# Cross attention in a decoder layer: products of query and key weights made on chip, raw inputs as keys

### Which function is being tuned?

```
Q_char = char @ Wq_c.T + bq_c ;  K_sub  = sub  @ Wk_s.T + bk_s ;  V_sub  = sub  @ Wv_s.T + bv_s
Q_sub  = sub  @ Wq_s.T + bq_s ;  K_char = char @ Wk_c.T + bk_c ;  V_char = char @ Wv_c.T + bv_c
char2sub = softmax(Q_char @ K_sub.T  / 16) @ V_sub
sub2char = softmax(Q_sub  @ K_char.T / 16) @ V_char
gate = sigmoid(concat(char2sub, sub2char) @ Wg.T + bg)
x = layernorm(x1 + gate * char2sub + (1 - gate) * sub2char)
```

### What does the change do?

The scores of one direction are (x1 Wq' + bq)(c Wk' + bk)'. The changed kernel multiplies the two weight matrices once, on chip, in fp32, ahead of iteration 0 (`fold_weights`, `fold_out`, `fold_low`), so that the query side becomes x1 (Wq' Wk) + bq Wk and the key side is the raw input. Two kinds of features are made instead of four: one from x1 (emptied by VectorE), one from the context (by ScalarE). The part of a score that is constant along a row of keys is kept in the maximum: it comes from two columns added to the values (256 to 258 wide), and three small operations on GpSimd subtract it, add it again and scale the result (`cross_shift`), in place of one scaling on VectorE. ScalarE copies x1T a second time, unrounded, to serve as keys. The values come in four evacuations of 258 columns instead of two of 512. The context's raw input is loaded later, behind the scores that read the previous one.

```diff
 # TensorE
+            def fold_weights():
+                pe.wait_ge(wx_loaded, 16)
+                pe.wait_ge(later_loaded, 16 * len(LATER_LOADS))
+                for s, (q, k) in enumerate(((0, 1), (2, 3))):
+                    for m in range(DC):
+                        for c in range(DC):
+                            last = pe.matmul(bank[6 + s][:, m * D:(m + 1) * D], wx_raw[:, q, c, m * P:(m + 1) * P], wx_raw[:, k, c, :],
+                                             start=(c == 0), stop=(c == DC - 1))
+                last.then_inc(folded, 1)
...
-            def cross_values(g, j):
+            def cross_values(g, j, s):
...
-                split_product(bank[6 + j][:, 0:D], lambda a, c: cT[:, a, c, tok], lambda b, c: wxv[:, b, 0, c, :], DC)
-                split_product(bank[6 + j][:, D:2 * D], lambda a, c: x1T[:, a, c, tok], lambda b, c: wxv[:, b, 1, c, :], DC).then_inc(xv_done, 1)
+                split_product(bank[6 + j][:, 0:VW], lambda a, c: src[:, a, c, tok], lambda b, c: wxv[:, b, s, c, :], DC).then_inc(xv_done, 1)
...
-                for s, (q, k) in enumerate(((QC, KS), (QS, KC))):
+                for s, keys in enumerate((cT_raw, x1T_raw)):
                     for c in range(DC):
-                        last = pe.matmul(bank[6 + j][:, s * T:(s + 1) * T], feat[:, q, c, tok], feat[:, k, c, tok],
+                        last = pe.matmul(bank[6 + j][:, s * T:(s + 1) * T], feat[:, s, c, tok], keys[:, c, tok],
                                          start=(c == 0), stop=(c == DC - 1))
...
                     if s == 3:
-                        features(i - 1, 0)
+                        features(i - 1, 1)
                     if s == 4:
                         transpose_out(i, 0)
-                        features(i - 1, 1)
                         transpose_qk(i + 1, 0)
                     if s == 5:
                         project_v(i + 1, 0)
-                        features(i - 1, 3)
+                        cross_values(i - 1, 0, 1)
                     if s == 6:
-                        cross_values(i - 1, 1)
+                        cross_values(i - 1, 0, 0)
+                        cross_values(i - 1, 1, 0)
                         project_qk(i + 1, 1)
...
                     if s == 4:
-                        features(i - 1, 2)
+                        features(i - 1, 0)
                     if s == 5:
                         transpose_xn(i - 2, 0)
                         transpose_xn(i - 2, 1)
-                        cross_values(i - 1, 0)
+                        cross_values(i - 1, 1, 1)
 # ScalarE, x1T_out
+                act.activation(x1T_raw[:].rearrange("p c (j t) -> p j c t", j=G), bank[5][:].rearrange("p (j c t) -> p j c t", j=G, c=DC), ACT.Copy)
 # VectorE, cross_maxima
-                need(dve, xprobs_ready, n - 1)
-                need(dve, xmax_made, n + 1)
-                dve.tensor_scalar(xbias[:, j], xnmax[:, j], float(D) ** -0.5, None, ALU.mult).then_inc(xmax_ready, 1)
 # VectorE, body
                     if s == 4:
                         normalise_heads(i, 0)
-                        features_out(i - 1, 1)
                         qkT_low(i + 1, 0)
 # GpSimd
+            def cross_shift(g):
+                if not exists(g):
+                    return
+                need(pool, xv_ready, 2 * G * (g + 1))
+                need(pool, xmax_made, G * (g + 1))
+                c = values[:, :, :, D:D + 1].rearrange("p g s o -> p g (s o)")
+                pool.tensor_tensor(xshift[:], xnmax[:], c, ALU.subtract).then_inc(xshift_made, 1)
+                need(pool, xshift_made, 2 * g + 1)
+                pool.tensor_tensor(xshift[:], xshift[:], c, ALU.add).then_inc(xshift_made, 1)
+                need(pool, xprobs_ready, G * g)
+                need(pool, xshift_made, 2 * g + 2)
+                pool.tensor_tensor(xbias[:], xshift[:], xscale[:], ALU.mult).then_inc(xmax_ready, 1)
...
                 rope_products_of(i + 1, 1)
                 rope_sums(i + 1, 1)
+                cross_shift(i - 1)
                 norm1_root(i, 0)
-                split_context(i)
```

More of the change, by code:

```diff
@@ L50 @@
 PASSES = ((0, 0), (0, 1), (1, 0))
-QC, KC, KS, QS = 0, 1, 2, 3
+VW = D + 2
+XSCALE = float(D) ** -0.5
 def need(engine, semaphore, value):
@@ L75, in decoder_attention @@
         wo = sb("wo", [P, 2, DC, D], F32R)
-        wx = sb("wx", [P, 2, 4, DC, D], F32R)
-        wxv = sb("wxv", [P, 2, 2, DC, D], F32R)
+        wx = sb("wx", [P, 2, 2, DC, D], F32R)
+        wxv = sb("wxv", [P, 2, 2, DC, VW], F32R)
         wg = sb("wg", [P, 2, 2 * DC, D], F32R)
@@ L82, in decoder_attention @@
         shared = sb("shared", [P, WCOLS])
-        feat = shared[:, 0:8 * GT].rearrange("p (k c t) -> p k c t", k=4, c=DC)
-        values = shared[:, 8 * GT:8 * GT + G * 2 * D].rearrange("p (g n) -> p g n", g=G)
+        feat = shared[:, 0:4 * GT].rearrange("p (k c t) -> p k c t", k=2, c=DC)
+        values = shared[:, 4 * GT:4 * GT + G * 2 * VW].rearrange("p (g s n) -> p g s n", g=G, s=2)
         bqkv = sb("bqkv", [P, 3 * D])
         bo = sb("bo", [P, D])
-        bxv = sb("bxv", [P, 2 * D])
+        bxv = sb("bxv", [P, 2, VW])
         bg = sb("bg", [P, D])
@@ L92, in decoder_attention @@
         bx = sb("bx", [P, 4, DC])
+        folded_bias = sb("folded_bias", [P, 2, DC])
         rope_cos = sb("rope_cos", [P, 2 * H, HD // 2])
@@ L128, in decoder_attention @@
         x1T = sb("x1T", [P, 2, DC, GT], F32R)
+        x1T_raw = sb("x1T_raw", [P, DC, GT])
         xnmax = sb("xnmax", [P, 2, 2])
+        xshift = sb("xshift", [P, 2, 2])
         xbias = sb("xbias", [P, 2, 2])
+        xscale = sb("xscale", [P, 2, 2])
         xsum = sb("xsum", [P, 2, 2])
@@ L156, in decoder_attention @@
         bank = [ctx.enter_context(nc.psum_tensor(f"bank{k}", [P, 512], F32)) for k in range(8)]
-        w_loaded = [sem(f"w_loaded{k}") for k in range(6)]
+        w_loaded = [sem(f"w_loaded{k}") for k in range(5)]
+        wx_loaded = sem("wx_loaded")
         first_loaded = sem("first_loaded")
@@ L205, in decoder_attention @@
         x1T_ready = sem("x1T_ready")
+        folded = sem("folded")
+        folded_high = sem("folded_high")
+        folded_ready = sem("folded_ready")
+        fold_columns = sem("fold_columns")
+        columns_high = sem("columns_high")
+        columns_ready = sem("columns_ready")
         feat_done = sem("feat_done")
@@ L212, in decoder_attention @@
         xmax_made = sem("xmax_made")
+        xshift_made = sem("xshift_made")
         xmax_ready = sem("xmax_ready")
@@ L256, in decoder_attention @@
         block = ctx.enter_context(nc.Block())
-        W_PARTS = ((wqk, d["wqk"]), (wv, d["wv"]), (wo, d["wo"]), (wx, d["wx"]), (wxv, d["wxv"]), (wg, d["wg"]))
+        W_PARTS = ((wqk[:], d["wqk"]), (wv[:], d["wv"]), (wo[:], d["wo"]), (wxv[:, :, :, :, 0:D], d["wxv"]), (wg[:], d["wg"]))
         FIRST_LOADS = ((bqkv, "bqkv"), (rope_cos, "rope_cos"), (rope_sin, "rope_sin"))
-        LATER_LOADS = ((bo, "bo"), (bxv, "bxv"), (bg, "bg"), (nw, "nw"), (br, "br"), (bx, "bx"), (wr, "wr"))
-        N_FIXED = 7
+        LATER_LOADS = ((bo[:], "bo"), (bxv[:, :, 0:D], "bxv"), (bg[:], "bg"), (nw[:], "nw"), (br[:], "br"), (bx[:], "bx"), (wr[:], "wr"))
+        N_FIXED = 10
         FIRST_PARTS = 2
@@ L268, in weight_pieces, with part, staged @@
             for tile, src in W_PARTS:
-                cols = tile.shape
                 width = 1
-                for s in cols[2:]:
-                    width *= s
+                for n in tile.shape[2:]:
+                    width *= n
                 yield tile, src, at, width
                 at += width
[L276 to L281, removed]
+        W_STAGED = WCOLS - 4 * DC * D
+        wx_raw = shared[:, W_STAGED:WCOLS].rearrange("p (k c n) -> p k c n", k=4, c=DC)
+        def part(tile, a):
+            return tile[:, a]
+        def staged(tile, at, width):
+            piece = shared[:, at:at + width]
+            if len(tile.shape) == 4:
+                return piece.rearrange("p (c n) -> p c n", c=tile.shape[2])
+            return piece.rearrange("p (k c n) -> p k c n", k=tile.shape[2], c=tile.shape[3])
         FIRST_FULL, LAST_FULL = 3, NG - 3
@@ L327, in _ @@
             load_weights(range(1, len(W_PARTS)))
+            sp.dma_start(wx_raw, d["wx"].rearrange("p (k c n) -> p k c n", k=4, c=DC)).then_inc(wx_loaded, 16)
             for tile, name in LATER_LOADS:
-                sp.dma_start(tile[:], d[name]).then_inc(later_loaded, 16)
+                sp.dma_start(tile, d[name]).then_inc(later_loaded, 16)
             def kblocks(g, j):
@@ L360, in body @@
                         sp.dma_start(x2_dram[:, bass.ts(n, 1), :], x2[:, j:j + 1, :]).then_inc(x2_stored[j], 16)
+                if exists(i):
+                    need(sp, cT_ready, i)
+                    need(sp, xscores_done, G * i)
+                    sp.dma_start(cT_raw[:], d["cT"][:, :, bass.ts(i, GT)]).then_inc(cT_loaded, 16)
+                if exists(i - 2):
```

(118 more changed lines are left out.)

20 lines of the change are left out of this document (9 added, 11 removed).

### What did one profiled run look like?

How to read it: one execution, slowest core, us unless ns; L and a number is a source line. 1 busy time by engine, 2 the same in 40 slices (tenths; PEclk the granted TensorE clock), 3 DMA queues, 4 the chain that set the end, 5 groups by cost and what they waited for, 6 DMA issues and landing times. The chain is left out here.

```text
span 2122.2 us, 45732 instructions
## 1 busy us (share of the span) xinstructions
PE 1820.2 (86%) x14194; PEld 1560.3 (74%) x14194; DVE 1560.8 (74%) x3755; ACT 850.3 (40%) x2424; POOL 1112.6 (52%) x1606
## 2 busy tenths in 40 slices
PE   5999999999999999999999999831195989999960
PEld 3788888888888888888888888731194878888850
DVE  4678777877777777777777777758861877777748
ACT  3444454445444544444444445410121434333310
POOL 5555455545554555555455545310004788888833
PEclk9999999999999999999999999975555999999985
DMA  3111111111111111111111111010002545444428
GB/s 114 39 41 50 44 44 41 48 43 44 49 40 43 45 51 38 43 45 51 38 45 43 50 39 43 27 36 0 1 2 86 143 125 127 128 125 125 125 29 310
DMA packets 133377, 135.71 MB, mean 64 GB/s; under 512 B 32208, under 2 KB 117840, under 8 KB 129104
## 3 DMA queue, kind: packets, MB, share of 16 engines
q1 hardware_dynamic: 116688, 109.37, 17.1%
q0 software_dynamic: 14336, 17.35, 4.8%
q10 hardware_dynamic: 2304, 8.39, 1.0%
HBM read 83.56 MB, written 34.67 MB: 56 GB/s over the span
## 5 line engine op out<-in xcount | busy, mean ns | idle before, releaser
L833 ACT ACTIVATE probs_a<-bank,nmax 128x128 f32<-128x128 f32 x1024 | 292.0, 370 | 436.8 <-DVE nmax L1035 436.8
L570 PE MATMUL bank<-kblock,qkT 128*128 128x512 f32 x768 | 268.8, 458 | 0.0
L1035 DVE TENSOR_REDUCE nmax<-bank 128x4 f32<-128x512 f32 x256 | 175.9, 687 | 93.5 <-PE bank L570 93.4
L1767 PE MATMUL cbank<-xeT,w 128*128 128x512 f32 x768 | 196.8, 415 | 29.3 <-ACT h_full L1821 23.9
L425 POOL TENSOR_TENSOR by_cos<-qkb,rope_cos 128x512 f32<-128x512 f32 x64 | 82.0, 1281 | 234.6 <-DVE qkb L1011 234.6
L1767 PEld LDWEIGHTS cbank<-xeT,w 128*128 128x128 f32 x768 | 150.5, 199 | 70.7 <-ACT h_full L1821 29.9
L1784 PE MATMUL cbank<-w,h 128*128 128x256 f32 x1536 | 183.8, 280 | 0.6 <-DVE h L1865 0.6
L1821 ACT ACTIVATE h_full<-cbank,b 128x512 f32<-128x512 f32 x128 | 88.0, 688 | 235.1 <-PE cbank L1767 180.6
L1784 PEld LDWEIGHTS cbank<-w,h 128*128 128x128 f32 x1536 | 180.7, 188 | 1.8 <-DVE h L1865 1.0
L1044 DVE COPY probs_T<-bank 128x512 f32<-128x512 f32 x256 | 174.1, 680 | 0.4 <-PE bank L589 0.4
L570 PEld LDWEIGHTS bank<-kblock,qkT 128*128 128x128 f32 x768 | 147.0, 191 | 22.5
(11 more groups left out here) (243 smaller groups left out, 4532.7 us busy)
## 6 DMA issues: line engine op xcount, KB each, us to landing
w_raw<-in_w SPq DMA_DIRECT2D x32, 1024.0 KB, 4.9
kblock<-qkT SPq DMA_DIRECT2D x1024, 16.0 KB, 1.8
normed_rows<-row SPq DMA_DIRECT2D x64, 136.0 KB, 1.7
xT_raw<-in_xT SPq DMA_DIRECT2D x64, 128.0 KB, 2.9
cT_raw<-in_cT SPq DMA_DIRECT2D x32, 256.0 KB, 3.1
xb<-in_x SPq DMA_DIRECT2D x32, 256.0 KB, 3.0
x_rows<-x SPq DMA_DIRECT2D x64, 128.0 KB, 1.7
total_d<-x_rows SPq DMA_DIRECT2D x16, 512.0 KB, 5.2
```

The costliest lines, as they stand in the source:

```text
L570: last = pe.matmul(bank[t % 2][:], qkT[:, j, a, c, :], kblock[:, b, c, h0:h0 + HU, :].rearrange("p h k -> p (h k)"), start=False, stop=(k ...
L833: last = act.activation(probs_a[:, t, h], bank[t % 2][:, h * T:(h + 1) * T], ACT.Exp, bias=nmax[:, UNITS * j + t, h:h + 1])
L1035: dve.tensor_reduce(out=nmax[:, UNITS * j + t], in_=bank[t % 2][:].rearrange("p (h k) -> p h k", h=HU), axis=AX_X, op=ALU.max, negate=True ...
L1767: last = pe.matmul(bank[m % 2][:], w1[:, k, a, c, m * P:(m + 1) * P], xeT[:, b, c, :], start=(s == 0 and c == 0), stop=(s == 2 and c == DC ...
```

### How long did it take before?

| | |
|---|---|
| time, median of 3 runs | 2127.41 us (2124.74 to 2128.79) |
| span of the profiled execution | 2122.2 us (the slowest of the three runs took 2128.79 us, the fastest 2124.74 us) |
| TensorE busy, whole span | 1820.2 us, 86% |
| VectorE, GpSimd, ScalarE busy | 74%, 52%, 40% |
| TensorE busy in 900 to 1200 us | 295.0 of 300 us, granted clock 1.00 |
| VectorE busy in 900 to 1200 us | 231.8 of 300 us |

### Did it help?

Change in run time: +3.9%.

The changed kernel takes 2211.52 us, median of 4 runs (2207.13 to 2213.42), beside 2126.3 us before: a ratio of 1.0394, 95% interval 1.038 to 1.0407. It is slower by 85 us, where 19 us had been forecast.

A forecast was written before the change was run, and what follows sets the result against it. Outside the start and expert stages TensorE was taken as the bound, 98% busy in attention. +0.5 us a group times 31, about +15 us, plus 3 us at the start, gave 2145 us, range 2092 to 2172.

The forecast's parts named there:

- this wait: Cross exponentials: their bias, made on GpSimd behind the next group's rope sums, starts the first one late; 2.3 us a group charged.
- sum of +0.5 us a group: Whole group: -3.3 us of dropped features, +1.5 us waiting for x1T, +2.3 us for the late exponentials.
- credit for the dropped features: TensorE in the attention stage: two of four feature blocks dropped, 3.3 us a group, 1.5 of it turning into waiting.
- The part in step 4: Dropped block ahead of the next group's query and key transposes: about 1.5 us becomes waiting for VectorE's x1T.
- The part in step 5: The other dropped block of features, about 1.65 us of TensorE work a group, with no new wait charged against it.
- The start: Ahead of the pipeline: folding the weights, less the rounding it replaces, adds an estimated 3 us once.
- credit for the rounding of the old weights: Ahead of the pipeline: the rounding that folding replaces is subtracted from its cost; net 3 us, no separate size given.
- The named way to the other side: Attention groups: VectorE and ScalarE run ahead, both waits about 1.2 us, 0.9 us a group remains, about 2102 us; faster 0.34.

### Why the prediction had the direction right and the size wrong

**The main cause of the loss: the bias of the cross exponentials stands on GpSimd behind the rope sums of the next group.** The kernel before with this part alone takes 2204.2 us, 79 us more; the changed kernel with the bias back on VectorE takes 2142.5 us, 69 us less; with the three small operations moved ahead of the rope sums it takes 2179.4 us, 32 us less. The changed kernel takes 2211.5 us, the one before 2126.3. The forecast named this wait and priced it at 2.3 us a group. An iteration has eight steps, the s of the diff. In groups whose clock stayed up, step 7, which has the cross exponentials, grew from 5.11 to 7.27 us and step 0 behind it from 4.02 to 4.18: 2.3 us. That term was right, and by the mechanism that the forecast gave: the first exponential comes 2.7 us into step 7 instead of 0.4.

**The forecast's sum of +0.5 us a group failed in the credit for the dropped features.** It took 3.3 us of TensorE work (two of four blocks of features) off a group, gave 1.5 back as a wait for VectorE's x1T in step 4, and let the rest, 1.8 us, stand as gain. Measured over steps 3 to 6, the gain is 0.5 us a group. The part in step 4 was judged nearly rightly: the whole block became waiting, and the step takes 6.89 us after 6.87. The part in step 5 was not: 1.65 us of TensorE work left it, and it got shorter by 0.61 us. From step 3 to step 5 VectorE hardly rests, and the change leaves it as much work there as it had. The evacuation of features that it drops in step 4 (0.87 us) returned nothing ahead of step 5: behind it VectorE now waits 0.48 us for ScalarE's qkT, and the two operations on x that follow take 1.44 us instead of 1.22. So the copy of the probabilities that TensorE needs in step 5 begins 9.44 us after the first product of step 4, where it began 9.41 us after it. Before and after:

```profile
1003.57 0.38 PE L567 MATMUL bank<-mask,ident_bf 128*128 128x512 bf16 x1
...
1012.98 0.67 DVE L1044 COPY probs_T<-bank 128x512 f32<-128x512 f32 x1
```

```profile
1023.94 0.38 PE L604 MATMUL bank<-mask,ident_bf 128*128 128x512 bf16 x1
...
1029.68 0.69 DVE L1100 TENSOR_TENSOR qkT<-bank,qkT 128x512 fp32r<-128x512 f32 x1 [0.48 <-ACT qkT L907]
...
1033.38 0.68 DVE L1118 COPY probs_T<-bank 128x512 f32<-128x512 f32 x1
```

Busy times from step 3 to step 5 of one group, before and after (behind the length come TensorE, its weight loads and VectorE):

```profile
1000.00:1016.30 16.30, 15.66 (x133) 13.55 (x133) 13.93 (x33) 7.49 (x22) 11.35 (x22) 1.00 0.19 54
```

```profile
1020.20:1036.00 15.80, 13.42 (x112) 10.85 (x108) 13.88 (x32) 7.27 (x21) 11.53 (x22) 1.00 0.15 38
```

TensorE's busy time fell by 2.2 us, VectorE's by 0.05, and the stretch by 0.5. With a block of cross values moved into the gap of step 4 the changed kernel took 2211.1 us, the same: more TensorE work ahead only made it wait later. In the changed kernel with the bias back on VectorE (2142.5 us), VectorE's statistics of one sequence were moved behind x1T: step 4 fell by 1.4 us, step 5 grew by 1.7 us or more, and the time rose to 2176.3 us. TensorE was 98% busy before, yet in these steps VectorE, with 85%, was right behind it.

**The clock was left out.** In every third group of the changed kernel the granted clock fell to 0.50, the 1.2 GHz level, from 1003.2 to 1006.7 us in one of them, behind stretches in which TensorE was busy for 0.68 of 2 us and 0.74 of 1 us; the eight products of the weighted values then took 3.36 us after 2.00 before. It adds 1.2 us to such a group, 0.4 us on average. The page "TensorE: Matmul & The Clock Gate" of the Trainium skill (Part 1) says that the engine's clock has these two levels and that a lack of activity brings the lower one; the trace agrees on both levels, 0.50 and 1.00, and here some activity was left when the clock fell. Why it is one group of three stays open. So a group has -3.3 + 1.7 (x1T) + 1.0 (step 5) + 2.3 (bias) + 0.4 (clock) and 0.05 in step 6, about +2.2 us by terms and +2.17 as measured (42.20 to 44.37 us), 65 us by the last group; the forecast's +0.5 lacks the terms of step 5 and of the clock. (It read a group as about 41 us; the sum does not use that.)

**The start was sized at 3 us and took 14.6.** The forecast's credit for the rounding of the old weights held: TensorE's next product behind VectorE's last weights (wg) begins at 31.18 us, where it began at 33.94, 2.8 us earlier. The folding was mis-sized. The sixteen fp32 products (6.7 us), a hand-over (2.0 us), the single-column products (8 us, from 39.9 to 47.9) and a last hand-over (0.6 us) stand in one chain of 17.3 us ahead of the first full iteration, most of it at the lower clock (0.59 on average from 30 to 48.5 us). In the run with the bias back on VectorE, where the granted clock in that stretch was 0.82, the same start took 11.8 us instead of 14.6. Draining the pipeline costs 7.3 us more, which the forecast did not have; its cause was not followed.

**The named way to the other side** (VectorE and ScalarE run ahead, the waits come to 1.2 us each, 2102 us) did not occur. Even with the bias on VectorE the changed kernel stays at 1.0076 of before, 17 us slower: a group takes 42.0 to 42.9 us against 42.2. Of the 19.4 us between the profiled spans 11.8 are gone before the pipeline runs, 0.9 in the groups and 6.7 behind the last scores: even without the wait for the bias the 32 groups only came out even, after the falls of the clock (0.3 us a group on average) and 0.3 us more in step 0; of the 3.3 us of TensorE work dropped in each nothing was left to pay for the start and the end.

### What carries over to other kernels?

Before work taken from the busiest engine is counted as gain, go through the same stretch for the next engine. Here its busy time was 85% of the stretch and did not fall; the difference was 2.4 us, and for 3.3 us of dropped work 0.5 us was had. A small step on a chain that the busiest engine waits for belongs on an engine whose queue is free at that moment: three operations of 0.2 us cost 2.3 us a group, about half of it by their place behind 1.4 us of other work. The rest is put down to there being three of them and to the wait for both sequences; that is read from the trace, and no run tried it. One-time work in front of a pipeline counts in full when nothing else can run beside it, as the 17.3 us of folding did.

### What did the runs show of the hardware?

In every third group of the changed kernel the granted clock fell to 0.50 behind 1.6 us of waiting in step 7 (1.32 and 0.26 us, with other work in between). The groups next to it have the same waits, and there it stayed at 1.00 (a group of 43.98 us against 45.16). When the wait of step 7 was taken away by putting the bias back on VectorE, the fall moved to the wait of step 4 (980 to 982 us at 0.55), which had been there in the changed kernel without it. So it did in the kernel with the bias between rope products and rope sums (step 4 at 7.9 us in every third group).

The eight products of the weighted values (128x256) took 3.36 us mostly at the lower clock and 2.00 us at the higher. GpSimd did take its work in order: the bias began at 1000.07, right behind the rope sums, though the second of its maxima (998.59, 0.42 us long) had been done for 1.0 us; with the bias ahead of the sums it began 1.0 us earlier in its step (0.88 us behind the weight load of its mask instead of 1.86). For GpSimd that agrees with the page "TensorE: Matmul & The Clock Gate" of the Trainium skill, whose specification table has the queues of VectorE, ScalarE and GpSimd as strictly first in, first out.
